# A mixture-of-experts stage: the inner layer in fp32 on two halves of the rows in place of three bf16 passes

## Chip, core and metric
One core of a Trainium2 chip runs the whole program. The metric is the device time of one execution in microseconds (us), as the median of several runs. The profile is of one execution.

## What is computed
The program is a model with 8 stages on 16 batches of 1056 rows (1024 from an image, 32 from text) and 64 features. The change is in the last one, a mixture of 16 experts of which each row uses two:

```
xn = layernorm(h)                                   # 1056 x 64 per batch
gate_logits = xn @ gate_w + gate_b                  # 16 experts
topk_vals, topk_idx = top_k(gate_logits, 2)
topk_w = softmax(topk_vals)
hidden = relu(einsum('bsh,ehf->bsef', xn, w1) + b1) # 64 -> 128, every expert
expert_out = einsum('bsef,efh->bseh', hidden, w2) + b2
moe = sum(topk_w * expert_out[chosen])
y = xn + moe
h = h + layernorm(y) * gamma + beta
```

All of it is float32, and the choice of two experts makes the logits sensitive to rounding.

## The kernel before, in words
`l1_experts` (L2946) computes all 16 experts for every row and weighs them with gates that are zero for those not chosen. A batch is cut into 3 chunks of 352 rows (`CHUNK`), and a chunk into tiles of 128, 128 and 96 rows. Experts go in 8 pairs. A first block of the program loads the weights. A second one prepares batch 0: its normalised rows, its gates and the hidden tiles of its first chunk. Then `two_batches` (L3297) runs 8 times, for two batches (6 chunks, 48 pairs) each, the six in the middle as one loop.

The normalised rows are written twice side by side (`xn`, 2 x 64 columns), so that the transposes (`turn`, L3113) give a tile of 128 rows whose two halves are the same 64 features. An fp32 product is made of three bf16 passes in this form: `split_weights` (L97, called at L3066 and L3067) cuts each weight into bf16 parts, and `split_moving` (L88, called from `keep_turned`, L3122) does the same with the turned rows by five VectorE operations per chunk. The parts lie on both halves of the rows, so that each pass over 128 rows sums two partial products (`PASSES`, L108).

In `hidden` (L3200) TensorE makes one expert's 128 hidden features for the 352 rows of a chunk, in three passes, into one of two PSUM tiles, `ps_h[:, e % 2]`. Expert n waits until ScalarE has kept expert n-2 (`s_ht` at n-1). ScalarE keeps it with Relu and bias (`keep_hidden`, L3208). The outer layer (L3387) is in fp32 already: the two experts of a pair go to the two halves of the columns of the array, into one `ps_y` tile, of which there are three. VectorE multiplies it by the gates (`gate`, L3440), and POOL sums (`half_sum`, L3341).

The order on each engine is written out by hand. On TensorE (L3370) each pair is: the inner layer of the two experts for the next chunk, then the outer layer of the two for this chunk, for which VectorE must have taken the outputs of three pairs before (`s_ga`, L3385). At fixed pairs other work is put in: the turning back of the sums (`turn_back`, pair 4 of each chunk), the next batch's transposes (`turn`, after pairs 6 and 7 of a batch's first chunk; the one of its third chunk waits until the first chunk is kept, since it takes the same half of `ps_a`), the logits (`logits`, L3127, after pair 2 of the second chunk; it waits for all three chunks) and the turned gates (`turn_gates`, after pairs 6 and 7 there; it waits for the finished gates). On VectorE (L3428) the gating of each pair is followed at the same points by the mean, the variance, the normalising, `keep_turned` (pairs 6 and 7 of the first chunk, pair 0 of the second), the largest two, the choice, the gates, and the final layer norm of a batch before. VectorE runs its list in order, so what stands ahead of a gating delays it.

Of the kernel before, what the change touches and what calls it, by code (L numbers as in the profile page):

```python
# [6 lines left out]
BF16 = mybir.dt.bfloat16  # L7
# [7 lines left out]
C = 64  # L15
# [72 lines left out]
def split_moving(dve, chain, src, parts, rest, done):  # L88

    chain(dve.tensor_copy(parts[:, 0], src))  # L90
    chain(dve.tensor_tensor(rest, src, parts[:, 0], ALU.subtract))
    chain(dve.tensor_copy(parts[:, 1], rest))
    dve.tensor_copy(parts[0:C, 2], parts[0:C, 0])
    dve.tensor_tensor(parts[C:2 * C, 2], rest[C:2 * C], parts[C:2 * C, 1], ALU.subtract).then_inc(done, 1)


def split_weights(dve, chain, w, mid, parts):  # L97

    chain(dve.tensor_copy(parts[0:C, 0], w[0:C]))
    chain(dve.tensor_copy(parts[C:2 * C, 1], w[C:2 * C]))  # L100
    chain(dve.tensor_tensor(w[0:C], w[0:C], parts[0:C, 0], ALU.subtract))
    chain(dve.tensor_tensor(w[C:2 * C], w[C:2 * C], parts[C:2 * C, 1], ALU.subtract))
    chain(dve.tensor_copy(mid, w))
    chain(dve.tensor_copy(parts[C:2 * C, 0], mid[C:2 * C]))
    chain(dve.tensor_tensor(parts[0:C, 1], w[0:C], mid[0:C], ALU.subtract))


PASSES = ((0, 0), (1, 0), (2, 1))  # L108
# [2830 lines left out]
EXPERTS = 16  # L2939
PAIRS = EXPERTS // 2  # L2940
FF = 128
CHUNK = 352
# [3 lines left out]
def l1_experts(nc, w, h_in, h_out, gates_t):  # L2946
# [5 lines left out]

    with ExitStack() as ctx:
        k = Space(nc, ctx, "f")
        w1f = k.sb("w1f", [2 * C, EXPERTS * FF])
        w1m = k.sb("w1m", [2 * C, EXPERTS * FF], BF16)
        w1 = k.sb("w1", [2 * C, 2, EXPERTS * FF], BF16)
        b1 = k.sb("b1", [FF, EXPERTS])
        w2 = k.sb("w2", [FF, EXPERTS, C])
        wgf = k.sb("wgf", [2 * C, EXPERTS])  # L2960
        wgm = k.sb("wgm", [2 * C, EXPERTS], BF16)
        wg = k.sb("wg", [2 * C, 2, EXPERTS], BF16)
        bg = k.sb("bg", [128, EXPERTS])
        b2 = k.sb("b2", [2 * C, PAIRS])
        gamma = k.sb("gamma", [128, C])
        beta = k.sb("beta", [128, C])
        eye = k.sb("eye", [128, 128])
        both = k.sb("both", [2 * C, C])
        iota = k.sb("iota", [128, EXPERTS])
# [4 lines left out]
        mu = k.sb("mu", [128, NT])  # L2974
        var = k.sb("var", [128, NT])
        std = k.sb("std", [128, NT])
        xt = k.sb("xt", [2 * C, 2, 3, 3, CHUNK], BF16)
        rest = k.sb("rest", [2 * C, CHUNK])
        lg = k.sb("lg", [128, NT, EXPERTS])
        top = k.sb("top", [128, NT, 8])  # L2980
        who = k.sb("who", [128, NT, 8], U32)
# [21 lines left out]
        ps_a = k.ps("ps_a", [128, 2, 512])  # L3003
        ps_h = k.ps("ps_h", [128, 2, 512])
        ps_y = k.ps("ps_y", [128, 3, 512])
        ps_f = k.ps("ps_f", [128, 512])
        s_w = k.sem("weights_in")
        s_chain = k.sem("dve_step")
# [6 lines left out]
        s_xt = k.sem("transposes_kept")  # L3015
# [7 lines left out]
        s_h = k.sem("hidden")  # L3023
# [18 lines left out]
        with nc.Block() as block:  # L3042
            @block.sync
            def _(sp):
                for dst, name in ((w1f, "f_w1"), (b1, "f_b1"), (w2, "f_w2"), (wgf, "f_wg"), (b2, "f_b2p"), (eye, "eye"), (both, "f_both"), (iota, "f_iota")):
                    sp.dma_start(dst[:], w[name]).then_inc(s_w, 16)
                sp.dma_start(bg[:], w["f_bg"].partition_broadcast(128)).then_inc(s_w, 16)
                sp.dma_start(gamma[:], w["f_gamma"].partition_broadcast(128)).then_inc(s_w, 16)
                sp.dma_start(beta[:], w["f_beta"].partition_broadcast(128)).then_inc(s_w, 16)
                sp.wait_ge(s_w, 176)  # L3050

            @block.gpsimd
            def _(pool):
                chain = Chain(pool, s_pchain)
                chain(pool.memset(x[:], 0.0))
                chain(pool.memset(lg[:], 0.0))
                chain(pool.memset(top[:], 0.0))
                chain(pool.memset(who[:], 0))
                chain(pool.memset(moe[:], 0.0))
                chain(pool.memset(base[:], 0.0))  # L3060

            @block.vector
            def _(dve):
                chain = Chain(dve, s_chain)
                dve.wait_ge(s_w, 176)
                split_weights(dve, chain, w1f[:], w1m[:], w1[:])  # L3066
                split_weights(dve, chain, wgf[:], wgm[:], wg[:])  # L3067
        k.rewind()


# [51 lines left out]
        def keep_turned(dve, chain, r, to, chunks):  # L3122
            for c in chunks:
                dve.wait_ge(s_tr, 3 * r + c + 1)
                split_moving(dve, chain, ps_a[:, c % 2, 0:CHUNK], xt[:, to, c], rest[:], s_xt)

        def logits(pe, r, to):  # L3127
            pe.wait_ge(s_xt, 3 * (r + 1))
            for t in range(NT):
                n = WIDTHS[t % 3]  # L3130
                col = 352 + EXPERTS * t
                for a, (mine, theirs) in enumerate(PASSES):
                    last = pe.matmul(ps_a[0:n, 1, col:col + EXPERTS], xt[:, to, t // 3, mine, 128 * (t % 3):128 * (t % 3) + n], wg[:, theirs],
                                     start=a == 0, stop=a == 2)
            last.then_inc(s_lg, 1)

        def two_largest(dve, chain, r):
# [62 lines left out]
        def hidden(pe, n, u, e, at):  # L3200

            if n >= 2:
                pe.wait_ge(s_ht, n - 1)
            for a, (mine, theirs) in enumerate(PASSES):
                last = pe.matmul(ps_h[:, e % 2, 0:CHUNK], w1[:, theirs, FF * e:FF * (e + 1)], xt[:, at, u % 3, mine], start=a == 0, stop=a == 2)  # L3205
            last.then_inc(s_h, 1)

        def keep_hidden(act, n, u, e):  # L3208
            act.wait_ge(s_h, n + 1)
# [36 lines left out]
        with nc.Block() as block:  # L3246
# [31 lines left out]
            @block.vector  # L3278
            def _(dve):
                chain = Chain(dve, s_chain)  # L3280
                means(dve, chain, 0)
                variance(dve, chain, 0)
                normalise(dve, chain, 0)
                keep_turned(dve, chain, 0, 0, range(3))
                two_largest(dve, chain, 0)
                choose(dve, chain)
                gates(dve, chain, 0)
                keep_gates(dve, 0, range(3))
# [8 lines left out]
        def two_batches(b, before, more):  # L3297
# [10 lines left out]
            with nc.Block() as block:  # L3308
# [120 lines left out]
                def _(dve):  # L3429
# [13 lines left out]
                    for u in range(CHUNKS):  # L3443
                        r, c = u // 3, u % 3
                        for i in range(PAIRS):
                            gate(u, i)
                            if r < inputs:
                                if (c, i) == (0, 0):
                                    means(dve, chain, r)
                                if (c, i) == (0, 2):  # L3450
                                    variance(dve, chain, r)
                                if (c, i) == (0, 4):
                                    normalise(dve, chain, r)
                                if (c, i) == (0, 6):
                                    keep_turned(dve, chain, r, 1 - r, (0,))
                                if (c, i) == (0, 7):
                                    keep_turned(dve, chain, r, 1 - r, (1,))
                                if (c, i) == (1, 0):
                                    keep_turned(dve, chain, r, 1 - r, (2,))
                                if (c, i) == (1, 2):  # L3460
                                    two_largest(dve, chain, r)
                                if (c, i) == (1, 3):
                                    choose(dve, chain)
                                if (c, i) == (1, 5):
                                    gates(dve, chain, r)
                                if (c, i) == (1, 6):
                                    keep_gates(dve, r, (0, 1))
                                if (c, i) == (1, 7):
                                    keep_gates(dve, r, (2,))
# [42 lines left out]
def early_fusion(nc, w, out):  # L3512

    def dram(name, shape, dt=F32):
        return nc.dram_tensor(name, shape, dt).ap()

    tokens, h1, h2, h3 = (dram(name, (ROWS, C)) for name in ("tokens", "h1", "h2", "h3"))
    image_tokens(nc, w, tokens)
    text_tokens(nc, w, tokens)
    l0_attention(nc, w, tokens, h1)  # L3520
    qk3 = dram("qk3", (BATCH * NH * 3 * QK, SEQ), BF16)
    vals = dram("vals", (ROWS, C))
    split = dram("split", (ROWS, C))
    maxima = dram("maxima", (3 * NH * NE, SEQ), BF16)
    attended = dram("attended", (BATCH * NH * NE * VS, SEQ))
    ffn_project(nc, w, h1, qk3, vals, split)
    ffn_attend(nc, w, qk3, vals, maxima, attended)
    ffn_finish(nc, w, h1, attended, split, h2)
    l1_attention(nc, w, h2, h3)
    l1_experts(nc, w, h3, out, dram("gates_t", (2 * EXPERTS, SEQ)))  # L3530
# [123 lines left out]
```

## Time and profile before

| | us |
|---|---|
| median of 3 runs | 12781.28 |
| lowest and highest | 12776.89, 12786.76 |
| the profiled execution, its own time | 12785.83 |
| its span | 12783.9 |
| expert stage, first load to the end | 11704 to 12784 |

The profile is read in windows here, since the expert stage is a twelfth of the span. Engines are PE (TensorE matmuls), PEld (its weight loads), DVE (VectorE), ACT (ScalarE) and POOL. An fp32 matmul shows as two records, so a pair of them as four. A record of a matmul is longer than the distance to the next one, since matmuls are pipelined; a row with x4 or x6 gives the time from the first start to the last end. PEclk 1.0 is 2.4 GHz, 0.5 is 1.2 GHz.

### The profile page before, as it was taken

How to read it: one execution, taken by the hardware profiler on the slowest of the kernel's cores; microseconds unless marked ns; L12 is line 12 of the kernel's file. 1: busy time of each engine (PE TensorE's matmuls, PEld its weight loads, DVE VectorE, ACT ScalarE, POOL GpSimd, SP SyncE). 2: the span in 40 equal slices, each digit the busy share in tenths (PEclk: the TensorE clock that was granted, in tenths of full speed). 3: DMA queues.
4: the chain of work that ended last, by engine and by line, in shares of the span. 5: the costliest groups of instructions: out<-in, count | busy, mean ns of one | idle time of the engine just before them, and what ended most of it. 6: DMA issues, size and time to landing. Idle time of an engine off the chain costs nothing. (4 is left out here: it accounts for less than half of the span.)

```text
span 12783.9 us, 168299 instructions
## 1 busy us (share of the span) xinstructions
PE 8638.3 (68%) x56014; PEld 5163.9 (40%) x56090; DVE 8980.0 (70%) x17020; ACT 6530.5 (51%) x11464; POOL 4490.4 (35%) x7575
## 2 busy tenths in 40 slices
PE   4655643454454454467999999955558898986887
PEld 4545532333343343233444444444534444443333
DVE  5766635888898888546666666646667887886665
ACT  0100013888888888413555555521137777774444
POOL 6777712665565555441000000011102222222333
PEclk8878855555555555557999999965569998997988
DMA  3333300000000000132111212111111111111433
GB/s 90 96 96 98 95 19 5 3 3 4 3 3 3 4 3 2 44 88 46 37 37 37 38 38 38 35 32 34 33 26 38 40 37 37 38 37 42 81 76 76
DMA packets 510825, 509.66 MB, mean 40 GB/s; under 512 B 340081, under 2 KB 402199, under 8 KB 507623
## 3 DMA queue, kind: packets, MB, share of 16 engines
q1 hardware_dynamic: 460743, 365.85, 13.0%
q0 software_dynamic: 49312, 134.45, 3.6%
q8 instruction: 373, 6.11, 0.2%
q14 instruction: 397, 3.25, 0.1%
HBM read 347.07 MB, written 83.80 MB: 34 GB/s over the span
## 5 line engine op out<-in xcount | busy, mean ns | idle before, releaser
L1259 ACT ACTIVATE cs_junk_a<-cs_s,cs_cand 128x1056 bf16<-128x1056 f32 (+1 forms) x1888 | 2190.8, 1161 | 315.8 <-POOL cs_cand L1243 238.3
L1965 ACT ACTIVATE ds_pt<-ds_ps 128x512 f32<-128x512 f32 (+2 forms) x2624 | 1418.4, 567 | 1084.4 <-PE ds_ps L1884 704.3
L1754 DVE TENSOR_REDUCE ds_mx<-ds_ps 128x2 f32<-128x1024 f32 (+3 forms) x1536 | 1423.2, 955 | 656.8 <-PE ds_ps L1723 481.4
L2751 ACT ACTIVATE es_ex<-es_sc,es_nmax 128x1056 bf16<-128x1056 f32 (+1 forms) x1152 | 1347.4, 1171 | 584.8 <-DVE es_sc L2784 584.5
L2784 DVE TENSOR_SCALAR_CACHE_REDUCE es_sc<-es_ps_s,es_tmin 128x1024 f32<-128x1024 f32 (+1 forms) x1152 | 1436.2, 1278 | 253.1 <-PE es_ps_s L2896 247.1
L362 POOL DMA_INDIRECT as_g<-in_fmap,as_idx x1024 | 1204.1, 1176 | 433.1 <-issue 309.0
L2896 PE MATMUL es_ps_s<-es_qt,es_kt 64*128 64x512 f32 (+1 forms) x4608 | 1313.0, 661 | 6.2 <-PEq L54 4.7
L1880 PE MATMUL ds_ps<-ds_q,ds_ky 99*128 99x512 bf16 (+4 forms) x5376 | 1024.1, 269 | 153.2 <-issue 103.8
L1158 DVE SCALAR_TENSOR_TENSOR cs_junk_p<-cs_s,cs_cand,cs_marks 128x1056 f32<-128x1056 f32 x832 | 1061.2, 1312 | 0.0
L1076 PE MATMUL cs_ps_s<-cs_eye,cs_s 128*128 128x128 f32 (+1 forms) x1296 | 290.2, 404 | 968.3 <-ACT cs_s L1067 968.3
L1720 PE MATMUL ds_ps<-ds_ky,ds_q 96*128 96x512 bf16 (+3 forms) x3072 | 847.0, 338 | 91.4 <-DVE ds_mx L1754 40.0
L452 PE MATMUL as_ps_t<-as_eye,as_m 128*128 128x128 f32 x4096 | 565.7, 305 | 473.6 <-DVE as_m L502 473.6
L1779 POOL TENSOR_SCALAR ds_m_<-ds_m_ 128x36 f32<-128x36 f32 x64 | 14.1, 220 | 2301.9 <-DVE ds_m_ L1766 2301.9
L1235 POOL TENSOR_SCALAR cs_hit<-cs_cnt 128x3 f32<-128x3 f32 (+1 forms) x832 | 445.5, 535 | 1000.2 <-ACT cs_junk_a L1259 989.5
L452 PEld LDWEIGHTS as_ps_t<-as_eye,as_m 128*128 128x128 f32 x4096 | 545.1, 218 | 510.6 <-DVE as_m L502 509.4
L1899 PE MATMUL ds_pso<-ds_pt,ds_v 128*32 128x512 f32 (+3 forms) x10752 | 730.0, 371 | 0.0
L1880 PEld LDWEIGHTS ds_ps<-ds_q,ds_ky 99*128 99x128 bf16 x5376 | 367.6, 97 | 887.0 <-ACT ds_pt L1965 582.7
L1155 DVE TENSOR_SCALAR cs_marks<-cs_s,cs_cand 128x1056 bf16<-128x1056 f32 x832 | 600.2, 763 | 126.7 <-issue 67.4
L3210 ACT ACTIVATE fs_ht<-fs_ps_h,fs_b 128x352 f32<-128x352 f32 x768 | 388.4, 550 | 521.2 <-PE fs_ps_h L3205 520.9
L1076 PEld LDWEIGHTS cs_ps_s<-cs_eye,cs_s 128*128 128x128 f32 (+1 forms) x1296 | 228.1, 210 | 1013.0 <-ACT cs_s L1067 1012.5
L1053 PE MATMUL cs_ps_s<-cs_kt,cs_qt 128*128 128x352 f32 (+1 forms) x864 | 427.0, 655 | 258.1 <-DVE cs_s L993 258.1
L2896 PEld LDWEIGHTS es_ps_s<-es_qt,es_kt 64*128 64x128 f32 (+1 forms) x4608 | 435.8, 187 | 386.9 <-issue 283.3
(519 smaller groups left out, 18569.0 us busy)
## 6 DMA issues: line engine op xcount, KB each, us to landing
fs_gb_all<-gates_t SPq DMA_DIRECT2D x96, 704.0 KB, 10.4
ds_q<-qk SPq DMA_DIRECT2D x384, 132.0 KB, 3.5
es_qt<-es_qt SPq DMA_DIRECT2D x128, 264.0 KB, 3.9
es_kt<-es_kt SPq DMA_DIRECT2D x128, 264.0 KB, 4.6
attended<-ds_ot SPq DMA_DIRECT2D x256, 70.1 KB
hs_ot<-attended SPq DMA_DIRECT2D x64, 280.5 KB
as_gq<-in_a_qfeat SPq DMA_DIRECT2D x16, 1024.0 KB
as_g<-in_fmap,as_idx POOLq DMA_INDIRECT x1024, 2.8
```

The lines of the kernel that those rows point to most:

```text
L362: pool.indirect_dma_start(g[:, t % GB, 4 * p:4 * p + 4].rearrange("p k c -> p (k c)"), None, fmap, bass.IndirectOffsetOnAxis(ap=idx[:, of, ...
L452: last = pe.matmul(ps_t[:, t % 2, i], m[:, t % 2, n, 2 * i:2 * i + 2, :].rearrange("p a c -> p (a c)"), eye[:], start=n == 0, stop=n == 3)
L1158: dve.scalar_tensor_tensor(junk_p[:, p], s[:, of, a], cand[:, of, a:a + 1], marks[:, p], ALU.is_ge, ALU.add, accum_out=both[:, p:p + 1]).t ...
L1259: act.activation(junk_a[0:n, t - LONE], s[0:n, of, t], ACT.Sign, bias=cand[0:n, of, t:t + 1], scale=-1.0, accum_out=cnt[0:n, of, t:t + 1]) ...
L1720: last = pe.matmul(p[:, a, 0:wide], qn[:, 2 * pair + a, 128 * t:128 * t + 128], kn[:, 512 * c:512 * c + wide], start=True, stop=not edge)
L1754: dve.reduce_max(mx[:, t, c, 2 * pair:2 * pair + 2], ps1[:, u % 2, :, 0:wide], axis=AX).then_inc(s_p1k, 1)
L1880: last = pe.matmul(ps2[0:m, u % 2, col:col + wide], ky[:, n, 128 * j:128 * j + m], q[:, n, e, s0:s0 + wide], start=True, stop=not edge)
L1899: last = pe.matmul(pso[32 * e:32 * e + 32, o % 2, at:at + wide], v[0:m, n, j, :], pt[0:m, u % NP, col:col + wide], start=j == 0, stop=j == ...
L1965: act.activation(pt[0:m, u % NP, 0:wide], ps2[0:m, u % 2, 0:wide], ACT.Exp).then_inc(s_e, 1)
L2751: act.activation(ex[0:n, u % 2], sc[0:n, hh, t], ACT.Exp, bias=nmax[0:n, t, h:h + 1], scale=-1.0, accum_out=z[0:n, t, h:h + 1]).then_inc(s ...
L2784: dve.tensor_scalar(sc[0:n, hh, t, 0:LAST], ps_s[0:n, u % NP].rearrange("p a n -> p (a n)"), -0.125, tmin[0:n, hh, t:t + 1], ALU.mult, ALU ...
L2896: last = pe.matmul(ps_s[0:n, u % NP, c], kt[rows, p % 2, copy, row_tile(t)], qt[rows, p % 2, copy, 512 * c:512 * (c + 1)], start=True, sto ...
```

## The change
The inner layer and the logits are made in fp32, one matmul each. The even expert of a pair uses the upper half of the rows (partitions 0 to 63) of the weights and of the turned rows, the odd one the lower half. The logits use the upper half alone. The turned rows are kept by one copy, the weights are used as loaded, and `split_weights`, the block that calls it and the tiles for it are gone. Waits and signals stay where they were.

```diff
-        w1f = k.sb("w1f", [2 * C, EXPERTS * FF])
-        w1m = k.sb("w1m", [2 * C, EXPERTS * FF], BF16)
-        w1 = k.sb("w1", [2 * C, 2, EXPERTS * FF], BF16)
+        w1 = k.sb("w1", [2 * C, EXPERTS * FF])
...
-        wgf = k.sb("wgf", [2 * C, EXPERTS])
-        wgm = k.sb("wgm", [2 * C, EXPERTS], BF16)
-        wg = k.sb("wg", [2 * C, 2, EXPERTS], BF16)
+        wg = k.sb("wg", [2 * C, EXPERTS])
...
-        xt = k.sb("xt", [2 * C, 2, 3, 3, CHUNK], BF16)
-        rest = k.sb("rest", [2 * C, CHUNK])
+        xt = k.sb("xt", [2 * C, 2, 3, CHUNK])
...
-            @block.vector
-            def _(dve):
-                chain = Chain(dve, s_chain)
-                dve.wait_ge(s_w, 176)
-                split_weights(dve, chain, w1f[:], w1m[:], w1[:])
-                split_weights(dve, chain, wgf[:], wgm[:], wg[:])
...
         def keep_turned(dve, chain, r, to, chunks):
             for c in chunks:
                 dve.wait_ge(s_tr, 3 * r + c + 1)
-                split_moving(dve, chain, ps_a[:, c % 2, 0:CHUNK], xt[:, to, c], rest[:], s_xt)
+                dve.tensor_copy(xt[:, to, c], ps_a[:, c % 2, 0:CHUNK]).then_inc(s_xt, 1)
...
-                for a, (mine, theirs) in enumerate(PASSES):
-                    last = pe.matmul(ps_a[0:n, 1, col:col + EXPERTS], xt[:, to, t // 3, mine, 128 * (t % 3):128 * (t % 3) + n], wg[:, theirs],
-                                     start=a == 0, stop=a == 2)
+                last = pe.matmul(ps_a[0:n, 1, col:col + EXPERTS], xt[0:C, to, t // 3, 128 * (t % 3):128 * (t % 3) + n], wg[0:C], start=True, stop=True)
...
-            for a, (mine, theirs) in enumerate(PASSES):
-                last = pe.matmul(ps_h[:, e % 2, 0:CHUNK], w1[:, theirs, FF * e:FF * (e + 1)], xt[:, at, u % 3, mine], start=a == 0, stop=a == 2)
-            last.then_inc(s_h, 1)
+            rows = slice(C * (e % 2), C * (e % 2) + C)
+            pe.matmul(ps_h[:, e % 2, 0:CHUNK], w1[rows, FF * e:FF * (e + 1)], xt[rows, at, u % 3], start=True, stop=True).then_inc(s_h, 1)
```

## Rows read from the trace of the kernel before

**Rows 1.** the page, section 1, and the granted clock of section 2
```profile
PE 8638.3 (68%) x56014; PEld 5163.9 (40%) x56090; DVE 8980.0 (70%) x17020; ACT 6530.5 (51%) x11464; POOL 4490.4 (35%) x7575
...
PEclk8878855555555555557999999965569998997988
```

**Rows 2.** windows: the expert stage, then two other stretches (busy us by engine, PEclk)
```profile
11700.00:12784.00 1084.00, 822.18 (x4848) 361.79 (x4848) 639.73 (x1662) 437.12 (x849) 384.86 (x313) 0.87 0.38 75
8400.00:9700.00 1300.00, 754.98 (x3868) 595.01 (x3873) 810.09 (x1511) 319.69 (x562) 159.31 (x215) 0.58 0.13 33
200.00:1600.00 1400.00, 822.08 (x5128) 733.54 (x5128) 935.01 (x1676) 134.06 (x276) 1052.95 (x893) 0.82 0.33 96
```

**Rows 3.** instruction groups, 11700 to 12784 (busy us, mean ns, idle before)
```profile
L3205 PE MATMUL fs_ps_h<-fs_xt,fs_w 128*128 128x352 bf16 x2304 | 453.4, 338 | 97.7 <-PEq L54 74.0 <-ACT fs_ht L3210 23.7
L3210 ACT ACTIVATE fs_ht<-fs_ps_h,fs_b 128x352 f32<-128x352 f32 x768 | 388.4, 550 | 521.2 <-PE fs_ps_h L3205 520.9
L3387 PE MATMUL fs_ps_y<-fs_ht,fs_w 128*64 128x352 f32 x1536 | 333.0, 516 | 24.6 <-DVE fs_part L3440 24.6
```

**Rows 4.** who TensorE waited for, 11780 to 12784 (us, times, longest us)
```profile
PE fs_ps_a L3119 <- DVE fs_xt L94: 37.8, 15, 3.3
PE fs_ps_a L3179 <- DVE fs_ga L3171: 30.7, 15, 2.6
PE fs_ps_y L3387 <- DVE fs_part L3440: 24.6, 8, 3.8
...
PE fs_ps_a L3133 <- DVE fs_xt L94: 9.2, 13, 1.9
```

**Rows 5.** timeline of an undisturbed pair (start us, us, engine, instructions)
```profile
12011.72 0.81 PE L3387 MATMUL fs_ps_y<-fs_ht,fs_w 128*64 128x352 f32 x4
...
12012.46 1.07 PE L3205 MATMUL fs_ps_h<-fs_xt,fs_w 128*128 128x352 bf16 x6
...
12013.18 1.00 ACT L3210 ACTIVATE fs_ht<-fs_ps_h,fs_b 128x352 f32<-128x352 f32 x2 [0.74 <-PE fs_ps_h L3205]
...
12014.20 1.07 PE L3205 MATMUL fs_ps_h<-fs_xt,fs_w 128*128 128x352 bf16 x6
```

**Rows 6.** fp32 on two halves of the rows in l1_attention: page group, timeline
```profile
L2896 PE MATMUL es_ps_s<-es_qt,es_kt 64*128 64x512 f32 (+1 forms) x4608 | 1313.0, 661 | 6.2 <-PEq L54 4.7
...
10507.38 1.13 PE L2896 MATMUL es_ps_s<-es_qt,es_kt 64*128 64x512 f32 x4
```

**Rows 7.** timeline, first and last instructions of the weight split
```profile
11712.02 1.22 DVE L99 CAST fs_w<-fs_w1f 64x2048 bf16<-64x2048 f32 x1 [13.16 <-DMA fs_beta<-in_f_beta]
...
11724.70 0.17 DVE L105 TENSOR_TENSOR fs_wg<-fs_wgf,fs_wgm 64x16 bf16<-64x16 f32 x1
```

**Rows 8.** timeline, keep_turned of one chunk and what waits for it
```profile
11858.25 0.52 DVE L90 CAST fs_xt<-fs_ps_a 128x352 bf16<-128x352 f32 x1
...
11860.00 0.52 DVE L94 TENSOR_TENSOR fs_xt<-fs_rest,fs_xt 64x352 bf16<-64x352 f32 x1
...
11860.66 0.49 PE L3119 MATMUL fs_ps_a<-fs_eye,fs_xn 128*128 128x128 f32 x3 [3.33 <-DVE fs_xt L94]
```

**Rows 9.** timeline, fp32 matmuls with small outputs, and the logits
```profile
11850.73 0.83 PE L3214 MATMUL fs_ps_f<-fs_both,fs_acc 128*128 128x64 f32 x6
...
11868.19 1.02 PE L3133 MATMUL fs_ps_a<-fs_wg,fs_xt 128*128 128x16 bf16 x27 [0.32 <-DVE fs_xt L94]
```

**Rows 10.** timeline of a pair at the clock of 0.5
```profile
11904.31 1.92 PE L3205 MATMUL fs_ps_h<-fs_xt,fs_w 128*128 128x352 bf16 x6 [7.38 <-PEq L54]
11906.16 1.44 PE L3387 MATMUL fs_ps_y<-fs_ht,fs_w 128*64 128x352 f32 x4
11907.53 1.94 PE L3205 MATMUL fs_ps_h<-fs_xt,fs_w 128*128 128x352 bf16 x6
```

**Rows 11.** timeline, first block: ScalarE keeps a pair, the next weights load
```profile
11750.92 1.01 ACT L3210 ACTIVATE fs_ht<-fs_ps_h,fs_b 128x352 f32<-128x352 f32 x2 [0.26 <-PE fs_ps_h L3205]
11751.52 0.26 PEld L3205 LDWEIGHTS fs_ps_h<-fs_xt,fs_w 128*128 128x128 bf16 x3 [0.55 <-ACT fs_ht L3210]
```

More of the change, by code:

```diff
@@ L3044, in _ @@
             def _(sp):
-                for dst, name in ((w1f, "f_w1"), (b1, "f_b1"), (w2, "f_w2"), (wgf, "f_wg"), (b2, "f_b2p"), (eye, "eye"), (both, "f_both"), (iota, "f_iota")):
+                for dst, name in ((w1, "f_w1"), (b1, "f_b1"), (w2, "f_w2"), (wg, "f_wg"), (b2, "f_b2p"), (eye, "eye"), (both, "f_both"), (iota, "f_iota")):
                     sp.dma_start(dst[:], w[name]).then_inc(s_w, 16)
```

## The prediction

> **What bounds the kernel now.** I read the page first, for the span and the engines [rows 1], then the table of windows, since only the last of eight stages is touched. The expert stage runs from 11704 us to the end. It is 1080 us long, 8.4% of the span, so even a tenth of the stage is less than 1% of the time. In its window TensorE is busy 822 of 1084 us, VectorE 640, ScalarE 437, POOL 385, and the mean granted clock is 0.87 [rows 2]. Next I read the groups of instructions: the three bf16 passes are the largest group, 453 us, ahead of ScalarE's Relu and the outer layer's fp32 matmuls [rows 3]. A busy sum does not yet say what a pair of experts costs, so the third view is the timeline of an undisturbed stretch: from one pair's first pass to the next pair's it is 1.74 us (12012.46 to 14.20), in which the six passes and then the four records of the outer layer follow each other almost without a gap, 0.74 us of it the outer layer (12011.72 to 12.46) and so 1.00 us the inner one [rows 5]. ScalarE keeps the two hidden tiles in 1.00 us, beside it. An undisturbed pair is therefore bound by TensorE's own order. In the list of waits, TensorE waits for VectorE besides: 37.8 us where the turn of a batch's third chunk waits for the first chunk to be split, 9.2 us before the logits, 30.7 us before the turned gates, and 24.6 us for the gated outputs [rows 4]. The last is eight waits of 3 us at the head of a call, where VectorE itself stands for the next rows from memory; the change doesn't touch them.
>
> A difference of 0.2%, 26 us, is about what a measurement of this kernel can tell from no change.
>
> **Part 1, the weight split goes.** Before, VectorE cuts the weights from 11712.02 to 11724.87 (11724.70 + 0.17), and the block's closing barrier waits for it [rows 7]. All other work of the block is done by then: the loads had landed, since the first split waited for them, and on POOL the block has only six fills of small tiles. With the split gone, the load of `w1` is what ends last. Removed: 12.9 us, all on the path. The loads have the same bytes as before. Sum: -13.
>
> **Part 2, the copy in place of five operations.** One `keep_turned` of a chunk takes from 11858.25 to 11860.52 (11860.00 + 0.52), with the steps between 2.30 us [rows 8]. What takes its place is one fp32 copy of 128x352 out of PSUM; the trace has none of that form with 128 rows, and the nearest row is the first of the five, the cast of the same tile, 0.52 us. I take 0.55 with its start. At worst it costs what the whole chain cost, which I exclude, since it is one instruction. Saved on VectorE: 1.75 us a chunk, 48 chunks, 84 us. Only what TensorE waits for counts:
> (a) The turn of the third chunk waits for the first chunk to be kept (the row of 3.33 us idle [rows 8]); 37.8 us in 15 times is 2.5 each [rows 4]. The copy signals 1.75 earlier, in 16 batches 28 us. Sum: -28.
> (b) The copies of the second and third chunk bring VectorE 3.5 us per batch ahead. After them it has the logits, the choice and the gates to do, and TensorE waits 9.2 + 30.7 = 39.9 us for these in the whole stage [rows 4], 2.5 per batch. 3.5 covers 2.5, so all of it goes: -40.
> (c) Against that stand the logits. 27 bf16 passes took 1.02 us. Now there are nine fp32 matmuls, each of two records, on one half of the rows alone, so that nothing overlaps. The nearest row is the turning back, six fp32 records with a load of 128 columns in 0.83 us; eighteen are between 2.1 and 2.5 us [rows 9]. I take 1.3 us more, on TensorE and ahead of VectorE's choice: 16 x 1.3 = +21.
> If the cover is gone, that is, if VectorE's backlog was not what TensorE really stood on, (a) and (b) are worth half; that is a bound of the range.
>
> **Part 3, the inner layer.** The price of two fp32 matmuls on the two halves of the rows stands in an earlier stage: four records of 64*128 with 512 columns in 1.13 us, that is, the two matmuls run beside each other; over all of the stage 4608 records of 0.661 us make 3046 us in 1313 us of busy time [rows 6]. For 352 columns I start from the outer layer's four records, also two fp32 matmuls beside each other: 0.81 us, and 0.74 until the next group [rows 5]. The new ones load 128 columns instead of 64. Both scale to the same: 0.81 + 0.05 = 0.86 us, 0.79 until the next group. So TensorE alone would need 0.79 + 0.74 = 1.53 us for a pair, 0.21 less than now.
> But the hidden tiles have two buffers, and the odd expert of a pair may not start before ScalarE has kept the odd one of the pair before. Before, the first expert's three passes ended early and ScalarE began 0.72 us after the pair's start [rows 5]. Now both experts end together: ScalarE begins at 0.86 + 0.10 = 0.96 (the 0.10 is the distance from the end of the third pass to 12013.18), keeps the two in 1.00, and the next load follows its first result 0.05 later (11750.92 + 0.55 to 11751.52 [rows 11], with 0.550 the mean of one [rows 3]). So the odd expert may start 0.96 + 1.00 + 0.05 = 2.01 us after the even one of the pair before. TensorE on its side reaches the next pair's even expert 1.53 us after the odd one's start. One turn of this chain is 3.54 us and spans two pairs: 1.77 us a pair, against 1.74. The saving on TensorE is eaten by the wait, and the pair is 0.03 longer. Of the 48 pairs of a call some 28 run undisturbed (counted on the timeline of one call; the others have a turn, a wait or a slow clock among them), in 8 calls 224: +7.
> At the half clock (1.2 GHz) a pair takes 3.22 us (11904.31 to 07.53), 1.37 of it the outer layer [rows 10], which is 1.85 times 0.74. The inner layer comes to 0.79 x 1.85 = 1.46, a pair to 2.83; ScalarE, whose time doesn't change, is then ready at 2.75 at the latest. Saved 0.39. A mean clock of 0.87 over 1084 us [rows 2] is about 280 us at the half clock, half of it with matmuls running, some 40 pairs: -16.
> The first block, 16 experts with nothing between: two copies less before the logits (-3.5 us and the wait of the third chunk), the logits at the half clock +2, and 0.3 us more for each of 8 pairs: zero, between -5 and +5.
>
> Here a rule stands against the row arithmetic. The Trainium skill (TensorE: Matmul & The Clock Gate, Measured speedup vs the span model) has packed matmuls cost one matmul and some 4 ns for each more. By it a pair would be 0.79 + 0.74 = 1.53 us and the 224 pairs worth 47 us less instead of 7 more; it leaves out who empties the output. The rows of the chain bear it out for TensorE alone; that it sets the pair's time is rival A.
>
> **Sum.** -13 - 28 - 40 + 21 + 7 - 16 = -69 us. The profiled execution took 12785.8 us (span 12783.9), 4.5 above the median of 12781.3. So the profiled time would be 12717, and the median 12712: 0.54% faster. Nearly all of it comes from VectorE and the prologue, and nothing from the fewer passes.
>
> **The rivals.**
> A, more gain: the odd expert's wait doesn't bite, since its first record is already loaded or the second load of each expert hides behind the other half's stream. For it: an undisturbed pair of 1.53 is what TensorE needs; against it: the chain above counts only seen distances. It gives 224 x 0.24 = 54 us less: 12658. Chance 0.08.
> B, the relief goes nowhere: VectorE comes free sooner, but the longer logits and the wait for ScalarE in the stretches now bound by VectorE take its place; only the prologue and a few us are left: 12766. For it: ScalarE and TensorE alternate more tightly than before. Chance 0.11.
> C, slower, the clock: the inner layer now runs staggered, half of the array at a time, and each pair leaves gaps of some 0.2 us. The stretch from 8400 to 9700 us, TensorE 58% busy, has a mean clock of 0.58; but the first stage, as little busy, has 0.82 [rows 2]. If half of the 384 pairs fall to 1.2 GHz, each costs 2.83 - 1.77 = 1.06: +204, in all 12916. It decides from 69 / 1.06 = 65 pairs more at the half clock on, a mean clock in the stage below 0.79. The l1_attention stage, with the same half-row matmuls, holds 0.9 and more [rows 1], which speaks against it. Chance 0.10.
> D, the two halves don't run beside each other here, since they stand behind a wait each: the inner layer is then twice 0.79 and a pair 2.3 us, 224 x 0.6 = +130: 12840. The row with 1.13 for four records speaks against it. Chance 0.04.
> Main case: 0.67.
>
> **How the numbers follow.** The main case has its own range of 12670 to 12750: below by the second load hidden (0.1 in each of 224 pairs, -22) and by fewer stretches at the half clock after shorter stalls (-20), above by half of (a) and (b) only (+34). With A and B the range is 12650 to 12775; outside are C, D and small tails, 0.18. Faster by over 0.2%, below 12756: the main case but for a tail, A, and little of B, together 0.75. Within 0.2%: 0.12, nearly all B. Slower: C and most of D, 0.13.
>
> **What would show it.** Right: no VectorE work before 11725's counterpart and a stage 13 us earlier under way; four records of 64*128 with 352 columns in about 0.86 us; undisturbed pairs that alternate between about 1.5 and 2.0 us or stay near 1.77, with TensorE's idle time before the odd expert put down to ScalarE L3210's counterpart, far more often than the 23.7 us of now [rows 3]; waits of the third chunk's turn below 15 us in all; those for the gates near zero; a mean clock in the stage of 0.85 or more. Wrong: pairs of 1.53 (A), the same 40 us of waits for the gates (B), a clock below 0.8 (C), records in a row instead of beside each other (D).

## The result, and the profile after

The changed kernel took 12690.8 us (median of 4 runs, 12687.5 to 12696.9), the kernel before 12784.0 beside it: a ratio of 0.9928, interval 0.9911 to 0.9945, 93 us faster. The forecast was 12712 in a range of 12650 to 12775.

The page of the changed kernel, which answers to [rows 1], and its expert stage in the table of windows (columns as in [rows 2]):

```profile
span 12685.6 us, 166268 instructions
...
PE 8631.5 (68%) x55102; PEld 5149.7 (41%) x55178; DVE 8844.5 (70%) x16814; ACT 6525.0 (51%) x11464; POOL 4500.7 (35%) x7575
...
PEclk8878855555555555557999999975559999998899
```

```profile
11690.00:12685.00 995.00, 824.66 (x3936) 353.13 (x3936) 505.16 (x1456) 430.66 (x849) 383.42 (x310) 0.88 0.42 81
```

VectorE has 135 us less to do in the stage (505 for 640 in [rows 2]); 109 of them are the four steps that went with the split of the turned rows, 13 the split of the weights. TensorE is as busy as before, 825 us for 822, although the three passes became one matmul. The stage takes 995.1 us, from its first load at 11690.5 to the end, against 1079.8 before: 84.7 less. The other 13.6 us of the two profiled spans lie ahead of the stage, in code that was not changed; over the profiled executions of all kernels of this study the stage began between 11683 and 11704 us. So I account for 85 us, and count the rest as the spread of the other stages. Of the 84.7 us, 12.9 go before the first load of rows and 75.7 from the loop's first outer layer on; the first block between the two got 3.9 longer.

The groups of instructions, as in [rows 3]:

```profile
L3191 PE MATMUL fs_ps_h<-fs_xt,fs_w 64*128 64x352 f32 x1536 | 431.7, 545 | 84.7 <-PEq L54 73.3 <-ACT fs_ht L3195 11.5
L3195 ACT ACTIVATE fs_ht<-fs_ps_h,fs_b 128x352 f32<-128x352 f32 x768 | 382.8, 549 | 471.2 <-PE fs_ps_h L3191 471.2
L3372 PE MATMUL fs_ps_y<-fs_ht,fs_w 128*64 128x352 f32 x1536 | 331.5, 514 | 27.7 <-DVE fs_part L3425 27.7
...
L3113 DVE COPY fs_xt<-fs_ps_a 128x352 f32<-128x352 f32 x48 | 24.8, 516 | 1.4 <-PE fs_ps_a L3107 1.3
```

One inner matmul of fp32 is two records, and their group is 432 us against 453 for the bf16 passes. The copy has 0.516 us, as the cast had. The waits of TensorE, as in [rows 4]:

```profile
PE fs_ps_y L3372 <- DVE fs_part L3425: 27.7, 8, 5.1
...
PE fs_ps_a L3107 <- DVE fs_xt L3113: 11.8, 12, 1.2
PE fs_ps_h L3191 <- ACT fs_ht L3195: 11.5, 17, 2.2
PE fs_ps_a L3165 <- DVE fs_ga L3157: 6.3, 15, 0.7
...
PE fs_ps_a L3120 <- DVE fs_xt L3113: 0.6, 1, 0.6
```

The turn of the third chunk lost 26 of 37.8 us, the gates 24 of 30.7, the logits all of 9.2 (the 0.6 left lies in the first block, which [rows 4] leaves out). The eight waits for gated outputs stayed. The timeline of an undisturbed stretch, as in [rows 5]:

```profile
11969.61 0.81 PE L3372 MATMUL fs_ps_y<-fs_ht,fs_w 128*64 128x352 f32 x4
11970.35 1.26 PE L3191 MATMUL fs_ps_h<-fs_xt,fs_w 64*128 64x352 f32 x4
11971.55 0.81 PE L3372 MATMUL fs_ps_y<-fs_ht,fs_w 128*64 128x352 f32 x4
11972.29 0.93 PE L3191 MATMUL fs_ps_h<-fs_xt,fs_w 64*128 64x352 f32 x4
...
11973.89 1.26 PE L3191 MATMUL fs_ps_h<-fs_xt,fs_w 64*128 64x352 f32 x4
```

From one outer layer's start to the next it is 1.94 and then 1.60 us (11969.61, 71.55, and the inner layers from 70.35 over 72.29 to 73.89): 3.54 us in two pairs, the number of the forecast's chain. The four inner records take 1.26 us in the one and 0.93 in the other, instead of 0.86, because the odd expert's begin later. At the half clock:

```profile
11759.32 1.54 PE L3191 MATMUL fs_ps_h<-fs_xt,fs_w 64*128 64x352 f32 x4 [21.35 <-PEq L54]
11760.79 1.44 PE L3372 MATMUL fs_ps_y<-fs_ht,fs_w 128*64 128x352 f32 x4
11762.16 1.55 PE L3191 MATMUL fs_ps_h<-fs_xt,fs_w 64*128 64x352 f32 x4
```

A pair is 2.84 us there (59.32 to 62.16), 3.22 in [rows 10]. And the place where one chunk is kept, as in [rows 8]:

```profile
11833.83 0.52 DVE L3113 COPY fs_xt<-fs_ps_a 128x352 f32<-128x352 f32 x1
...
11834.49 0.49 PE L3107 MATMUL fs_ps_a<-fs_eye,fs_xn 128*128 128x128 f32 x3 [1.21 <-DVE fs_xt L3113]
...
11837.02 0.58 DVE L3425 SCALAR_TENSOR_TENSOR fs_part<-fs_ps_y,fs_b,fs_gb_all 128x352 f32<-128x352 f32 x1 [1.76 <-PE fs_ps_y L3372]
```

The turn waits 1.21 us instead of 3.33, and VectorE has idle time again soon after.

### The profile page after: what moved, and what is told of

The parts are those of the page before. It is cut to its first block and busy times, and to the rows that moved or that the text cites. A ratio compares the mean times of both kernels' runs of the same rounds, so it can differ in the third digit from the quotient of the medians.

```text
span 12685.6 us, 166268 instructions
## 1 busy us (share of the span) xinstructions
PE 8631.5 (68%) x55102; PEld 5149.7 (41%) x55178; DVE 8844.5 (70%) x16814; ACT 6525.0 (51%) x11464; POOL 4500.7 (35%) x7575
## 5 line engine op out<-in xcount | busy, mean ns | idle before, releaser
L1155 DVE TENSOR_SCALAR cs_marks<-cs_s,cs_cand 128x1056 bf16<-128x1056 f32 x832 | 600.1, 763 | 120.7 <-issue 61.4
```

## The experiments

All were timed beside the kernel before, whose median in these sessions was 12778 to 12780. "The stage" is again the time from the first load of the experts' weights to the end of the profiled execution, 1080 us before and 995 after the change.

**1. Both experts on the same half of the rows.**

```diff
-            rows = slice(C * (e % 2), C * (e % 2) + C)
+            rows = slice(0, C)
```

> The changed kernel with both experts of a pair on the same half of the rows (the two halves hold the same numbers). Theory: the halves work beside each other, which keeps the inner layer of a pair at about 0.86 us; on one half the two stand in a row, twice 0.7 us. A pair without other waits then takes about 2.2 us in place of an average of 1.77, in 224 pairs about 100 us, and more at the half clock: 12770 to 12840. Rival: the wait for ScalarE sets the pair anyway, so that the second half brings little; then the time stays within 30 us of the changed kernel's 12691.

Measured: 13401.8 us, 1.0507 of the kernel before (1.0468 to 1.0546): 711 us more than the changed kernel. Neither number was near. The window of its stage, and its timeline at either level of the clock:

```profile
11696.00:13349.00 1653.00, 1551.87 (x3936) 653.80 (x3936) 507.79 (x1456) 473.85 (x849) 366.84 (x309) 0.56 0.26 49
```

```profile
12005.08 2.71 PE L3191 MATMUL fs_ps_h<-fs_xt,fs_w 64*128 64x352 f32 x4
12007.72 1.44 PE L3372 MATMUL fs_ps_y<-fs_ht,fs_w 128*64 128x352 f32 x4
```

```profile
12854.91 1.45 PE L3191 MATMUL fs_ps_h<-fs_xt,fs_w 64*128 64x352 f32 x4
...
12857.03 1.45 PE L3191 MATMUL fs_ps_h<-fs_xt,fs_w 64*128 64x352 f32 x4
```

At 2.4 GHz a pair takes 2.12 us (12854.91 to 12857.03), as the theory had it: without overlap the four records take 1.45 us each time, instead of 1.26 and 0.93 in turn. So the halves do work beside each other in the changed kernel. But the mean clock of the stage is 0.56 instead of 0.88; at 1.2 GHz the four records take 2.71 us and the outer layer another 1.44, so that most pairs take about twice as long. The size was missed because of the clock, which experiment 6 takes up.

**2. The four VectorE steps put back.**

```diff
-                dve.tensor_copy(xt[:, to, c], ps_a[:, c % 2, 0:CHUNK]).then_inc(s_xt, 1)
+                src, kept = ps_a[:, c % 2, 0:CHUNK], xt[:, to, c]
+                chain(dve.tensor_copy(kept, src))
+                chain(dve.tensor_tensor(rest[:], src, kept, ALU.subtract))
+                chain(dve.tensor_copy(low[:, 0], rest[:]))
+                dve.tensor_copy(low[0:C, 1], low[0:C, 0])
+                dve.tensor_tensor(low[C:2 * C, 1], rest[C:2 * C], low[C:2 * C, 0], ALU.subtract).then_inc(s_xt, 1)
```

> The changed kernel with the four further VectorE steps of the old keep_turned put back behind the copy, on spare tiles, and the signal after the last. Theory: most of the gain comes from VectorE's 1.75 us per chunk, so 60 to 85 us of the 93 come back: 12750 to 12775. Rival: the gain comes from the matmuls; then at most 30 us come back.

Measured: 12776.8 us, 0.9997 of the kernel before (0.9987 to 1.0007). 86 us came back, with the matmuls in fp32 and the weight split gone. The stage is 1074 us, 79 more than after the change. The rival falls: with fp32 matmuls and no weight split, but without VectorE's relief on the turned rows, the kernel can't be told from the one before.

**3. Three tiles for the hidden values, two for the outputs.**

```diff
-        ps_h = k.ps("ps_h", [128, 2, 512])
-        ps_y = k.ps("ps_y", [128, 3, 512])
+        ps_h = k.ps("ps_h", [128, 3, 512])
+        ps_y = k.ps("ps_y", [128, 2, 512])
...
-            if n >= 2:
-                pe.wait_ge(s_ht, n - 1)
+            if n >= 3:
+                pe.wait_ge(s_ht, n - 2)
...
-                            if s >= 3:
-                                pe.wait_ge(s_ga, s - 2)
+                            if s >= 2:
+                                pe.wait_ge(s_ga, s - 1)
```

The tiles are taken in turn, `ps_h[:, n % 3]` and `ps_y[:, s % 2]`.

> The changed kernel with three PSUM tiles for the hidden values in place of two and two for the outputs in place of three. Theory: the undisturbed pairs alternate between 1.56 and 1.97 us because the odd expert waits until ScalarE has kept the odd one before; with a third tile this wait goes and the pair falls to about 1.53 us, TensorE's own time. In 224 pairs that is 50 us less, against a few us lost where VectorE is behind with the outputs: 12640 to 12690. Rival: the alternation has another cause (the weight loads, the change of tiling); then undisturbed pairs stay at 1.77 on average and the time is that of the changed kernel or some 30 us longer.

Measured: 12677.4 us, 0.9922 of the kernel before (0.9906 to 0.9939), 13 below the changed kernel. The timeline of an undisturbed pair of it, and its waits:

```profile
12009.50 0.86 PE L3191 MATMUL fs_ps_h<-fs_xt,fs_w 64*128 64x352 f32 x4
12010.29 0.81 PE L3372 MATMUL fs_ps_y<-fs_ht,fs_w 128*64 128x352 f32 x4
12011.03 0.86 PE L3191 MATMUL fs_ps_h<-fs_xt,fs_w 64*128 64x352 f32 x4
```

```profile
PE fs_ps_y L3372 <- DVE fs_part L3425: 50.2, 12, 6.9
PE fs_ps_a L3107 <- DVE fs_xt L3113: 29.3, 14, 2.8
...
PE fs_ps_h L3191 <- ACT fs_ht L3195: 1.1, 1, 1.1
```

The pair falls to 1.54 us (12009.50 to 11.03), both inner matmuls side by side in 0.86. That is TensorE's own time from the forecast, 1.53, and it shows that the wait for ScalarE made up the 0.23 us between 1.54 and 1.77. In 224 pairs this is 52 us, but the stage gets only 14 shorter (981 us), and 8 of these lie in the first block; from the loop's first outer layer on it is 6 (918.6 us for 924.8). The rest is given back: TensorE comes sooner and waits longer for VectorE, 50 us for the gated outputs (28 after the change), 29 for the turn (12), 18 for the gates (6). The clock falls again during or just behind 7 of the 14 waits of the turn, behind none of the 12 after the change.

**4. The kernel before, with one cast per chunk.** It leaves out the low parts of the turned rows in the inner layer and the logits; they are zeros, filled once by POOL.

```diff
-                split_moving(dve, chain, ps_a[:, c % 2, 0:CHUNK], xt[:, to, c], rest[:], s_xt)
+                dve.tensor_copy(xt[:, to, c, 0], ps_a[:, c % 2, 0:CHUNK]).then_inc(s_xt, 1)
```

> The kernel before with one cast per chunk in keep_turned: the two lower bf16 parts of the turned rows are zeros, filled once, so the low parts of the products are left out. Matmuls, logits and the weight split are as before. Theory: VectorE's relief alone; undisturbed pairs stay at 1.74 us, and the waits for the third chunk's turn and the gates go: 60 to 90 us below the kernel before, 12695 to 12725. Rival: without the shorter matmuls the relief is worth only the 45 to 68 us of waits that the trace showed, or less.

Measured: 12694.4 us, 0.9938 (0.9922 to 0.9955): 86 below the kernel before, with all bf16 passes and with the weight split. Its stage is 995.6 us, that of the changed kernel. Its waits:

```profile
PE fs_ps_y L3388 <- DVE fs_part L3441: 26.4, 8, 4.6
PE fs_ps_a L3180 <- DVE fs_ga L3172: 18.5, 15, 1.3
...
PE fs_ps_a L3120 <- DVE fs_xt L3126: 13.0, 10, 1.6
```

So VectorE's relief alone is worth 84 us of the stage, near the 79 that experiment 2 gave back. With the split's 13 taken off too, the bf16 passes would stand at about 983 us, the fp32 form at 995: the new matmuls cost some 12 us net, 9 of them in the first block and 4 behind it.

**5. The kernel before with three hidden tiles.** The edit is that of experiment 3, on the bf16 kernel.

> The kernel before (three bf16 passes) with three PSUM tiles for the hidden values and two for the outputs, as in the run of the changed kernel with three. Theory: before, an undisturbed pair is bound by TensorE's own order, so it stays at 1.74 us and the time does not fall; two output tiles cost up to 40 us in the stretches where VectorE is behind: 12780 to 12830. Rival: the third tile helps in any case by 0.1 us a pair or more, 20 us and more below the kernel before.

Measured: 12780.4 us, 1.0002 (0.9992 to 1.0012), at the lower edge. Its undisturbed pairs stayed at 1.74 us. The third tile helps only where the wait for ScalarE binds, and that wait came with the change.

**6. Inner matmuls over all rows, half of the weights zero** (POOL clears that half once, behind the loads).

```diff
-            rows = slice(C * (e % 2), C * (e % 2) + C)
-            pe.matmul(ps_h[:, e % 2, 0:CHUNK], w1[rows, FF * e:FF * (e + 1)], xt[rows, at, u % 3], start=True, stop=True).then_inc(s_h, 1)
+            pe.matmul(ps_h[:, e % 2, 0:CHUNK], w1[:, FF * e:FF * (e + 1)], xt[:, at, u % 3], start=True, stop=True).then_inc(s_h, 1)
```

> The changed kernel with each inner matmul over all 128 rows in fp32, the weights of the lower half set to zero once, so the result is the same. The time of one matmul is that of the run with both experts on the same half (a pair of 2.12 us at the full clock), but all rows of the array take part. In that run the granted clock lay at the half level for most of the stage. If the half-empty array was the reason, the clock stays near 0.88 here and the time is 12750 to 12830. Rival: it was the row of two fp32 matmuls without overlap as such; then the clock falls here too and the time is above 13200.

Measured: 12790.6 us, 1.0009 (0.9999 to 1.0018), and a mean clock of 0.92 in the stage:

```profile
11698.00:12792.00 1094.00, 954.78 (x3936) 440.15 (x3936) 512.27 (x1456) 464.16 (x849) 377.69 (x310) 0.92 0.39 74
```

```profile
12220.05 1.45 PE L3192 MATMUL fs_ps_h<-fs_xt,fs_w 128*128 128x352 f32 x4
12221.43 0.81 PE L3373 MATMUL fs_ps_y<-fs_ht,fs_w 128*64 128x352 f32 x4
12222.18 1.45 PE L3192 MATMUL fs_ps_h<-fs_xt,fs_w 128*128 128x352 f32 x4
```

The records are as long as in experiment 1 (four in 1.45 us) and a pair as long (20.05 to 22.18, 2.13 us); the order, the waits that are written out and the other engines' work are the same. Only the rows taken differ, 128 instead of 64. Experiment 1 lay mostly at the half clock, this one not. So the half-empty array was the reason there, and the rival falls. What in an array used by half brings the clock down was not tried. With the clock held, the loss of the overlap costs 100 us (12790.6 for 12690.8), the size that experiment 1 was expected to show.

**7. Three tiles for both.** The turned-back sums share the first bank of `ps_a`, and TensorE waits for their users (`s_moe` before the transposes and the turned gates, `s_gtk` before the sums).

```diff
-        ps_h = k.ps("ps_h", [128, 2, 512])
+        ps_h = k.ps("ps_h", [128, 3, 512])
         ps_y = k.ps("ps_y", [128, 3, 512])
-        ps_f = k.ps("ps_f", [128, 512])
...
-                last = pe.matmul(ps_f[0:m, C * ti:C * ti + C], acc[:, 128 * ti:128 * ti + m], both[:], start=True, stop=True)
+                last = pe.matmul(ps_a[0:m, 0, C * ti:C * ti + C], acc[:, 128 * ti:128 * ti + m], both[:], start=True, stop=True)
```

> The changed kernel with three PSUM tiles for the hidden values and still three for the outputs; the turned-back sums go into the first bank of ps_a, with waits that keep its users apart. Theory: undisturbed pairs at 1.53 us, as with three and two tiles, and in the stretches where VectorE is behind no longer stalls than in the changed kernel: 12625 to 12665, below all others. Rival: VectorE's work bounds those stretches and takes the gain back; then 12665 to 12680.

Measured: 12672.4 us, 0.9916 (0.9899 to 0.9932), the lowest of the study, though it can't be told from experiment 3. It is below the kernel before, and 18 us below the changed one, with intervals of the two ratios that overlap. The rival's number, not mine:

```profile
PE fs_ps_y L3371 <- DVE fs_part L3431: 36.8, 8, 5.8
...
PE fs_ps_a L3106 <- DVE fs_xt L3112: 21.3, 10, 2.7
PE fs_ps_a L3164 <- DVE fs_ga L3156: 19.5, 15, 1.6
```

78 us of waits for VectorE against 46 after the change, with three output tiles. More tiles don't help there, which fits that VectorE's own list bounds these stretches.

**8. The four steps put back for the first chunk only.** The edit of experiment 2 under `if c == 0`.

> The changed kernel with the four further VectorE steps put back for the first chunk of each batch only. Theory: for the first chunk the turn of the third waits at once, so this third of the added work brings back 30 to 40 of the 86 us that all three brought back. Rival: VectorE's backlog, not that wait, is what counts, and each chunk is worth the same or the later ones all of it: 0 to 25 us.

Measured: 12733.8 us, 0.9967 (0.9955 to 0.9979): 43 above the changed kernel, half of the 86. The added work is a quarter of experiment 2's, not the third of the expectation: from the loop's first outer layer on VectorE is busy 26 us more than after the change, and 110 more there. Its stage is 1040.5 us, 45 more. Its waits:

```profile
PE fs_ps_a L3109 <- DVE fs_low L3121: 38.8, 16, 3.0
...
PE fs_ps_a L3175 <- DVE fs_ga L3167: 6.3, 15, 0.7
```

The turn's wait rises from 11.8 to 38.8, 27 us. The gates' wait stays at 6.3. So 18 of the 45 us are in no wait. The trace shows where they are: 53 of the 384 pairs start their outer layer at the half clock, 35 after the change. At 2.84 - 1.77 = 1.07 us each, 18 pairs are 19 us.

**9. The weight split done once more, for nobody.** 14 steps as in `split_weights`, onto spare tiles.

> The changed kernel with the split of the weights done once more, from the loaded weights onto spare tiles that nobody reads. Theory: all 14 VectorE steps lie on the path between the loads and the next block, 12.9 us: 12 to 14 us above the changed kernel. Rival: some of it is hidden, or a slower landing of the loads takes part; then under 8 us.

Measured: 12702.5 us, 0.9946 (0.9932 to 0.9959), 12 above the changed kernel; in the profile, the distance from the first weight load to the first load of rows rises from 8.9 to 21.9 us, by 13.0. The split lay on the path in full.

## Why the prediction was right, and where it was off

The forecast had 69 us less for the stage, measured are 84.7. Experiment 4 takes the missing 16 apart: VectorE's relief gave 84 us where the forecast had 28 + 40 = 68; the new matmuls cost 4 us from the loop's first outer layer on, where it had 21 + 7 - 16 = 12; and they cost 9 in the first block, which it had at zero in all (16 + 8 - 9). So part of the misses cancelled, and the largest is the size of one term, (a).

**The split**: -13 forecast, 13.0 in experiment 9. Right.

**The copy, first chunk (a)**: -28 forecast, from 1.75 us of each wait. Experiment 8 says 45. The wait itself moved as forecast (27 us); what was missed is what came after it. In the kernel before, the window up to the end of the 3.33 us stall, and the one behind it:

```profile
11855.00:11861.00 6.00, 2.67 (x20) 1.59 (x21) 5.68 (x13) 1.21 (x3) 0.00 (x0) 1.00 0.01 2
11861.00:11866.00 5.00, 5.00 (x22) 1.71 (x20) 4.85 (x8) 2.10 (x4) 3.52 (x3) 0.66 0.01 3
```

The second has a clock of 0.66 (the column before the last two): behind the stall TensorE fell to 1.2 GHz, and a pair there took 2.82 us (11863.24 to 66.06) in place of 1.74. The same place after the change:

```profile
11834.00:11840.00 6.00, 5.51 (x27) 2.12 (x27) 3.68 (x8) 2.60 (x6) 3.54 (x3) 1.00 0.01 4
```

stays at 1.00. Over the loop it is the same: the clock falls during or just behind 12 of the 15 waits of the turn before (2.5 us each) and 12 of 15 in experiment 8, and behind none of the 12 after the change (1.0 us each) and none of the 10 in experiment 4 (1.3). So a wait cost more than its own length. The step that failed is the size of (a), which took only the waits of the list.

**The copy, later chunks (b)**: -40 forecast, 34 to 43 measured (79 in experiment 2, or 86 by the medians, less the 45, or 43, of experiment 8). Right within the spread, but not by its price. The forecast took 1.75 us for each of the 48 chunks, from the row of a first chunk. The four steps of the second chunk are longer in 15 of 16 batches, and there POOL's sums run beside them:

```profile
11861.28 1.67 POOL L3345 TENSOR_TENSOR fs_part<-fs_part 128x704 f32<-128x704 f32 x1 [7.04 <-DVE fs_part L3440]
11861.60 0.52 DVE L91 TENSOR_TENSOR fs_rest<-fs_ps_a,fs_xt 128x352 f32<-128x352 f32 x1
...
11862.16 0.99 DVE L92 CAST fs_xt<-fs_rest 128x352 bf16<-128x352 f32 x1
11863.03 0.92 POOL L3350 TENSOR_TENSOR fs_part<-fs_part 128x352 f32<-128x352 f32 x1
11863.18 0.88 DVE L93 COPY fs_xt<-fs_xt 64x352 bf16<-64x352 bf16 x1
...
11864.03 0.93 POOL L3353 TENSOR_TENSOR fs_acc<-fs_first,fs_part 128x352 f32<-128x352 f32 x1
11864.07 1.27 DVE L94 TENSOR_TENSOR fs_xt<-fs_rest,fs_xt 64x352 bf16<-64x352 f32 x1
```

Elsewhere the last three take 0.34, 0.24 and 0.52 us. The whole chain is 4.30 us there in place of 2.27 and saves 3.78, so that VectorE comes 5.5 us per batch ahead for (b), not 3.5, and is relieved of 114 us in all, not 84. That changed little, because TensorE had only 2.5 us per batch to wait, which 3.5 covered already: by luck the wrong price stood above the cap that set the result.

**The logits (c)**: +21 forecast, 1.3 us each. The eighteen records take 2.0 us (the trace of the changed kernel at 11955.97 has seventeen of them in 1.93) in the place of 1.02, and the pair that holds them went from 2.60 us (experiment 4, same relief) to 3.38: +0.78, in 16 batches 12. The term was mis-sized because the nearest row has 64 output columns and was scaled with all of its length; the records with 16 columns are a little shorter, and of their 1.0 us more the pair feels 0.8.

**The undisturbed pair**: 1.74 to 1.77 forecast, 3.54 us for two, measured 3.54. The number and its cause are confirmed, the cause by experiments 3 (the wait taken away: 1.54) and 5 (no wait to take away before). The Trainium skill's rule for packed matmuls (TensorE: Matmul & The Clock Gate, Measured speedup vs the span model) holds here for the matmuls alone: in experiment 3 both together take 0.86 us, as one alone does in the trace of experiment 1, against 1.45 for the two in a row. The time of the pair follows it only once the hidden values have a third tile.

**The half clock**: -16 forecast from pairs of 3.22 becoming 2.83; the pair measured is 2.84. What the term gave is read best against experiment 4, which has the same relief of VectorE and the old matmuls: from the loop's first outer layer to the end it takes 920.6 us, the changed kernel 924.8. Logits and undisturbed pairs account for 12 + 7 = 19 more, so -15 is left for the half clock. Against experiment 2 (998.8 us there, 74 more than the changed kernel, for 75.7 before) it would be -21. The two don't agree closer, since the time at the half clock itself moves with the waits: in this stretch 209 us before, 164 after, 146 in experiment 4, 234 in experiment 2.

**The first block**: zero forecast. From the first load of rows to the loop's first outer layer it is 61.4 us, 57.4 before and 52.7 in experiment 4: the fp32 form costs 9 us there, since its matmuls all run at the half clock in pairs of 2.18 us, where the kernel before and experiment 4 have a mean clock of 0.68; the relief gives 5. +4 together, inside the bounds; the 5 are part of the 79 above.

**The rivals.** A (pairs of 1.53) needs a third tile, and even then gives 14 us and not 54, as VectorE takes it back. B is refuted by experiments 2 and 4. C, the falling clock, did not happen in the changed kernel (0.88 for 0.87), but its mechanism exists: experiment 1 is what it looks like, at 711 us. In the changed kernel the two halves are in use together for a part of each pair; that this is what kept the clock up fits experiments 1 and 6, and was not tried for its own sake. D is refuted by experiment 1's other half: in a row the four records take 1.45 us, in the changed kernel 0.93 and 1.26. (Its price, 224 x 0.6, is 134 and not 130; nothing hangs on it.)

The forecast's main sentence, that nearly all of the gain comes from VectorE and the prologue and nothing from the fewer passes, is what experiments 2, 4 and 9 show.

## What to carry to other kernels

When passes are taken off a bound engine, follow the chain of its output buffers before counting the gain: here two buffers and an engine that empties them in 1.00 us ate the 0.2 us a pair. A stall of TensorE costs what the clock loses behind it as well, so price a wait with the pairs that follow it. Where an edit removes operations from an engine that is not the busiest, look at what waits for exactly these: four VectorE steps per chunk were worth 79 to 84 us, where the whole change gave 85. And price such steps in each place where they stand, since the same ones took 1.75 us in one chunk and 3.78 in the next.

## What was not expected of the hardware

fp32 matmuls on one half of the rows alone, back to back with the outer layer's, brought the granted clock of the stage to 0.56, while the same matmuls over all 128 rows, as long and as many, had 0.92 (experiments 1 and 6). With the two halves used together it was 0.88. In experiment 1 TensorE was busy for 1552 of 1653 us, so a busy TensorE is no promise of the full clock.

The VectorE steps that read and write SBUF alone took 0.99, 0.88 and 1.27 us while POOL was summing, for 0.34, 0.24 and 0.52 otherwise, in all 15 cases against all 33. The step that reads the tile in PSUM took 0.52 us either way (L91). That POOL's sums are the cause fits all 48 chunks, and no run here takes them away.
